# A ViT tower layer on one core: lead maxima inside the emptying local pipeline, and expert rounds in three tile shapes

## The chip, the cores and the metric

One core of a Trainium2 chip runs the kernel. The metric is the device time of one execution in microseconds (us). The time before is the median of three runs.

## What is computed

The input is x (4 images, 64 channels, 56 x 56). The reference cut to what matters (h has 4 x 3136 tokens of 64 numbers):

```
h = windowed attention of x                # local: 4x4 windows, 8 heads, shifted by 2
q, k, v = n @ Wq.T, n @ Wk.T, n @ Wv.T     # n = layernorm(h), global: 3136 tokens per image
h = h + softmax(q @ k.T) * 64**-0.5 @ v
z = layernorm(h)
logits = mean of z over an image's tokens @ Wr + br    # router: two of 8 experts per image
top_w, top_i = the two largest of the balanced softmax
out = sum over the two: top_w * (gelu(z @ W1[e] + b1[e]) @ W2[e] + b2[e])
h = h + layernorm(out + z) * gamma + beta
```

The global attention needs the largest score of each query before it can take exponentials. The scores are n (Wq' Wk) n', so the kernel makes one 64 x 64 product of the two weights ("the weights' product"), splits it into three bf16 parts that add up to it, and multiplies the tokens by those.

## The kernel before, in words

The tokens are cut in tiles of 128; five tiles are a unit, 25 tiles (five units) an image, and there are 20 units. The work has three stages in one program, each engine with its own instruction list, and semaphores between them. PSUM has eight banks.

**Local stage** (lines 945 to 961 on PE, 736 to 741 on ScalarE, 1337 to 1389 on VectorE, 613 to 628 on GpSimd). It is a software pipeline: in round `it` each engine does stage z of unit `it - z`. The stages that matter here are the last: at stage 4 PE turns and projects the attention's output and VectorE adds the residual (`residual`), at stage 5 VectorE does the first part of a layer norm (mean removed, squared, summed, variance) and GpSimd the root, the scaling and the split into two fp16 halves (`root`, `scale_tokens`); at stage 6 PE turns these tokens into bank 2 (`tokens_turn`), and at stage 7 ScalarE copies bank 2 to `xt` (`tokens_t_copy`). So 28 rounds are run (20 units and 8 stages), though from round 24 on only stages 5 to 7 of the last units are left. The steps of the weights' product hang on the ends of rounds 21 to 24: `centre_weights` (21, VectorE), the product (21, PE, into bank 5), `product_max` (22, VectorE), a transpose of the maxima (22, PE, bank 6), `product_top` (23), its spreading by PE (23, bank 6) and `product_parts` (24).

At the end of the stage VectorE waits until all of `xt` is written, clears two buffers and signals `window_phase_done`; PE and ScalarE wait for that.

**Global stage**. `global_order` writes one list of steps that all engines follow. Q makes a unit's query products, M one 128 x 512 block pair of scores (two 128 x 512 matmuls, line 1000) whose row maxima VectorE takes with two reductions (line 1408), L the rest of the keys, T puts the maxima into the queries, E (line 1060) and the exponentials on ScalarE (line 773), V (line 1078) the weighted sum, F the end of a unit. The list begins with Q for unit 0, all 15 M of unit 0 and L: the lead maxima. Only then come the steps in which units overlap. `bank_order` gives each step one of seven banks (bank 4 holds the sums) by assumed times; a step waits for the last user of its bank.

**Experts** (lines 1121 to 1182). Per unit: `turn` transposes the unit's tokens to bank 0 (two 128 x 128 transposes and, for the fifth tile, two 64 x 64 matmuls with an identity), ScalarE copies them (line 791); `first` multiplies by W1 of both experts (line 1144, K = 64: a 64 x 128 tile of the array), ScalarE takes gelu (line 802); `second` multiplies by W2 (line 1155, a 128 x 64 tile); ScalarE copies (line 811); `turn_back` transposes back (again 128 x 128 and 64 x 64). A round of PE is first(u), turn(u+1), second(u-1), turn_back(u-2). VectorE then takes the layer norm's sums (lines 1553 to 1558), GpSimd the root (line 601, `root`), VectorE scales (line 1541, `norm_tail`), GpSimd applies gamma and adds h (lines 649 and 652, `out_rest`), and the sync engine's queue stores the unit. For the last unit VectorE does the last two steps. At units 2, 7 and 12 VectorE also prepares the next image's second weights (`weigh`). `keep_warm` multiplies for nothing to keep PE busy.

## Time and profile before

| | |
|---|---|
| median of 3 runs | 1016.24 us (1014.71 to 1019.44) |
| the profiled execution's own time | 1015.52 us |
| its span in the profile | 1013.7 us |
| PE busy | 936.5 us (92%) |
| VectorE, ScalarE, GpSimd busy | 750.1, 654.4, 215.0 us |
| TensorE's mean granted clock | 0.964 of full speed |

A profile shows one execution. Busy time counts an engine's instructions; idle time of an engine costs something only where it lies on the chain that ends last. PE stands for TensorE's matmuls, PEld for its weight loads, DVE for VectorE, ACT for ScalarE, POOL for GpSimd, SP for the sync engine. L1408 is line 1408. A row of a timeline shows start, length, engine, line, operation, what it writes and reads, how many, and in brackets how long the engine was idle before it and what ended that. Banks 3 and 4 are named "banks", the others "bank".

### The profile page before, as it was taken

To read this page: it belongs to the slowest core of one execution; us is meant where nothing else is said; L and a number is where in the kernel's file an instruction comes from. 1 tells how busy PE (TensorE), PEld (TensorE's weight loads), DVE (VectorE), ACT (ScalarE), POOL (GpSimd) and SP (SyncE) were. 2 spreads that over 40 slices of the span, in tenths; PEclk is the share of its full clock that TensorE was granted. 3 is DMA by queue.
4 is the path that set the end of the run, shared out by engine and by line. 5 is a ranking of instruction groups with operands and counts; after the bars stand their busy time and mean duration, and the time that the engine had idled before them with its cause. 6 is when DMAs were issued, how large, how long until landed. Compare 5 with 4: busy or idle time off the path is not lost.

```text
span 1013.7 us, 29036 instructions
## 1 busy us (share of the span) xinstructions
PE 936.5 (92%) x11923; PEld 606.7 (60%) x11923; DVE 750.1 (74%) x1588; ACT 654.4 (65%) x1428; POOL 215.0 (21%) x287
## 2 busy tenths in 40 slices
PE   4689999857999999999999999999999999999992
PEld 3567777623566666666666666666666666765551
DVE  6479999978776778777877787778777786324775
ACT  3578988713666666667666666666666666736671
POOL 3346765540000000000000000000000000101785
PEclk9799999966999999999999999999999999989996
DMA  9550000000000000000000000000000000001333
GB/s 155 70 67 4 4 4 4 4 2 1 2 1 2 2 2 1 2 2 2 2 1 3 1 2 1 2 2 2 2 2 2 2 1 2 2 1 43 77 91 91
DMA packets 48746, 16.71 MB, mean 16 GB/s; under 512 B 44200, under 2 KB 48360, under 8 KB 48616
## 3 DMA queue, kind: packets, MB, share of 16 engines
q1 hardware_dynamic: 48192, 14.28, 8.6%
q8 instruction: 95, 1.56, 0.7%
q10 hardware_dynamic: 424, 0.58, 0.2%
q14 instruction: 35, 0.29, 0.1%
HBM read 11.51 MB, written 6.49 MB: 18 GB/s over the span
## 4 chain that ended last, share of the span: by engine, by line
PE 83%; DVE 6%; issue 3%; ACT 3%; SPq 2%; POOL 2%; DMA 1%; ACTq 0%; POOLq 0%; DVEq 0%
PE banks L1078 26%; PE bank L1060 23%; PE bank L1000 5%; PE banks L1060 3%; PE bank L1155 2%; PE banks L1000 2%; ACT scr L720 2%; PE bank L909 2%; PE banks L872 2%; DVE scr L1408 2%; PE bank L1144 1%; PE bank L884 1%; PE bank L927 1%; PE banks L895 1%; PE banks L1144 1%
## 5 line engine op out<-in xcount | busy, mean ns | idle before, releaser
L773 ACT ACTIVATE scr<-bank,sc 128x320 f32<-128x320 f32 (+1 forms) x856 | 385.3, 541 | 162.2 <-PE bank L1060 156.9
L1408 DVE TENSOR_REDUCE scr<-bank 128x1 f32<-128x512 f32 x500 | 314.5, 683 | 27.4 <-PE bank L1000 22.7
L1078 PE MATMUL banks<-scr,xv 128*64 128x320 f32 (+1 forms) x1920 | 303.8, 430 | 0.0
L1060 PE MATMUL bank<-scr,xt 128*64 128x320 f16 (+1 forms) x3424 | 278.3, 298 | 0.4 <-DVE scr L1420 0.4
L1060 PEld LDWEIGHTS bank<-scr,xt 128*64 128x64 f16 x3424 | 193.4, 110 | 71.8 <-issue 14.7
L601 POOL TENSOR_TENSOR ln_s<-ln_s,nhalf 128x5 f32<-128x5 f32 x50 | 60.0, 1201 | 565.6 <-DVE ln_s L1206 494.3
L1078 PEld LDWEIGHTS banks<-scr,xv 128*64 128x64 f32 x1920 | 129.9, 137 | 67.7 <-issue 9.9
L1000 PE MATMUL bank<-xt,scr 64*128 64x512 f16 x500 | 94.3, 393 | 5.9 <-DVE scr L1408 5.3
L1408 DVE TENSOR_REDUCE scr<-banks 128x1 f32<-128x512 f32 x100 | 68.5, 685 | 27.8 <-PE bank L1000 27.1
L1333 DVE TENSOR_SCALAR scr<-scr,cs 128x320 f32<-128x320 f32 x160 | 72.4, 500 | 1.3 <-ACT scr L699 1.3
L1436 DVE RECIPROCAL scr<-bank 128x3 f32<-128x3 f32 (+1 forms) x39 | 6.7, 172 | 89.2 <-PE bank L1036 89.2
L720 ACT ACTIVATE scr<-banks 32x640 f32<-32x640 f32 x80 | 55.6, 694 | 9.2 <-PE bank L909 6.9
L1000 PEld LDWEIGHTS bank<-xt,scr 64*128 64x128 f16 x500 | 23.1, 94 | 59.9 <-ACT scr L773 35.9
L773 ACT ACTIVATE scr<-banks,sc 128x320 f32<-128x320 f32 (+1 forms) x104 | 55.9, 538 | 2.4 <-PE banks L1060 2.3
L634 POOL TENSOR_TENSOR h<-h,ber 128x320 f32<-128x320 f32 x20 | 17.3, 866 | 155.3 <-DVE xw L1212 155.3
L1060 PE MATMUL banks<-scr,xt 128*64 128x320 f16 (+1 forms) x416 | 45.2, 296 | 0.0
L1000 PE MATMUL banks<-xt,scr 64*128 64x512 f16 x100 | 39.4, 394 | 1.2 <-DVE scr L1408 1.2
L884 PE MATMUL bank<-scr 128*32 128x128 f32 x800 | 30.6, 286 | 7.7 <-issue 7.5
L758 ACT ACTIVATE scr<-banks 128x320 f32<-128x320 f32 (+1 forms) x20 | 8.6, 432 | 40.8 <-PE banks L1074 40.8
L909 PE MATMUL bank<-scr 128*32 128x72 f32 x1600 | 32.0, 229 | 2.6 <-issue 2.6
L802 ACT ACTIVATE scr<-bank,scr 128x320 f32<-128x320 f32 x40 | 21.3, 532 | 18.8 <-PE banks L1144 18.8
L574 POOL TENSOR_TENSOR scr<-scr 128x640 f32<-128x640 f32 x20 | 26.2, 1310 | 33.7 <-DVE scr L1305 33.0
(235 smaller groups left out, 1318.7 us busy)
## 6 DMA issues: line engine op xcount, KB each, us to landing
scr<-in_x SPq DMA_DIRECT2D x6, 756.0 KB, 8.3
tokens<-scr SPq DMA_DIRECT2D x20, 160.0 KB, 2.1
out<-tokens SPq DMA_DIRECT2D x52, 56.0 KB
scr<-in_experts SPq DMA_DIRECT2D x8, 129.0 KB, 2.1
scr<-in_x SPq DMA_DIRECT2D x2, 476.0 KB, 7.9
scr<-in_x SPq DMA_DIRECT2D x2, 280.0 KB, 6.2
cs<-in_cst ACTq DMA_DIRECT2D x1, 342.0 KB, 4.4
wt<-in_wts SPq DMA_DIRECT2D x1, 299.0 KB, 4.1
```

What stands on the lines that cost most here:

```text
L574: g.tensor_tensor(s, s, bc(mx.rearrange("p (n o) -> p n o", o=1), [128, UT * NH, WT]), ALU.subtract).then_inc(S["scores_shifted"], 1)
L601: g.tensor_tensor(y, var, nhalf[:, :], ALU.pow).then_inc(S["root_ready"], 1)
L720: a.activation(vb[u % 2][r, :, 16 * q:16 * q + 16].rearrange("p (i n) c -> p i n c", i=2), two[r, :].rearrange("p (i n) -> p i n", i=2)[:, ...
L773: a.activation(p32[g % NP][:, HF * hf:HF * hf + half(i)], out_bank("E", i, k, hf)[:, 0:half(i)], ACT.Exp, scale=sc[:, 1:2]).then_inc(S["ex ...
L802: a.activation(hs[u % 2][k][:, HF * side:HF * side + HF], bank[2 + n][:, 0:HF], ACT.Gelu, bias=chosen[:, bk_, X_B1:X_B1 + 1])\
L884: l = t.matmul(bank[5 + tt // 4][32 * q:32 * q + 32, tt % 4 * 128:tt % 4 * 128 + 128], qb[u % 2][:, p, :], km[:, p, :, :], start=True, sto ...
L909: l = t.matmul(bank[0][32 * q:32 * q + 32, tt * (C + NH):(tt + 1) * (C + NH)], pts[:, p, WT * w:WT * w + 2 * WT], vb[u % 2][:, w0 + w, :], ...
L1000: t.matmul(pair[side][:, 0:KC], qh[i % 3][r, tt * 128:tt * 128 + 128], xt[r, c0:c0 + KC], start=True, stop=True).then_inc(S["job_computed" ...
L1060: l = t.matmul(bk_[64 * side:64 * side + 64, 0:n], xt[:, c0:c0 + 64], q[i % 3][:, n * hf:n * hf + n], start=j == 0, stop=j == 1)
L1078: l = t.matmul(bank[4][64 * hf:64 * hf + 64, 0:half(i)], xv[:, kt, :], p32[s % NP][:, HF * hf:HF * hf + half(i)], start=k == 0, stop=k == ...
L1333: v.tensor_scalar(km[:, :, hh, :], halves(kk), cs[:, C_HEAD + hh:C_HEAD + hh + 1], None, ALU.mult).then_inc(S["key_head_masked"], 1)
L1408: v.tensor_reduce(mxk[i % 2][:, n // NKC, k:k + 1], out_bank("M", i, n, side)[:, 0:KC], AX.X, ALU.max).then_inc(S["job_used"], 1)
```

## The change

Local stage: every engine but GpSimd now runs 24 rounds. What was left of the last rounds becomes steps in the list of the global stage, behind lead maxima of unit 0: N behind the second M (VectorE's part of round 24), X behind the sixth and the tenth (PE's `tokens_turn` of units 18 and 19). ScalarE copies the tokens of unit 17 right after its rounds and those of units 18 and 19 after the first query copies. `bank_order` keeps bank 2 out of use until the last X. The waits for the whole of `xt` go; PE waits instead for the events that freed the other banks. The steps of the weights' product move to rounds 19 to 23 and use bank 1, and `product_max` and `product_top` move from the end of a round to behind `normed_out`.

Experts: the fifth tile's two matmuls have K = 128 (a 128 x 64 tile, with 64 columns of the identity moving) and are put beside `second`, which has that shape; the 128 x 128 transposes of both directions stand together; the tokens are turned two units ahead, and ScalarE's copy moves behind `sums_copy`.

```diff
@@ global_order
-            work = [("Q", 0, 0), ("Q", 0, 1)] + [("M", 0, n) for n in range(PAIRS)] + [("L", 0, 0)]
+            work = [("Q", 0, 0), ("Q", 0, 1)]
+            for n in range(PAIRS):
+                work += [("M", 0, n)] + {1: [("N", UNITS - 1, 0)], 5: [("X", UNITS - 2, 0)], 9: [("X", UNITS - 1, 0)]}.get(n, [])
+            work += [("L", 0, 0)]
@@ bank_order
+            free[2] = math.inf
...
+                if kind == "N":
+                    dve += 1900
+                    continue
+                if kind == "X":
+                    if i == UNITS - 1:
+                        free[2] = pe + 2500
+                    continue
@@ scalar
-            for it in range(UNITS + STAGES):
+            for it in range(UNITS + 4):
...
+            tokens_t_copy(UNITS - 3)
             a.wait_ge(S["product_part_ready"], 3)
...
                 if kind == "Q":
                     q_high(i, n)
+                    if (i, n) == (0, 1):
+                        tokens_t_copy(UNITS - 2)
+                        tokens_t_copy(UNITS - 1)
...
             input_t_copy(0)
+            input_t_copy(1)
             for u in range(UNITS):
                 hidden(u)
-                if u + 1 < UNITS:
-                    input_t_copy(u + 1)
                 if u >= 1:
                     sums_copy(u - 1)
+                if u + 2 < UNITS:
+                    input_t_copy(u + 2)
@@ tensor
-                if it == UNITS + 1:
+                if it == UNITS:
                     t.wait_ge(S["glob_weights_centred"], 3)
+                    t.wait_ge(S["keys_biased"], UNITS)
...
+                elif it == UNITS + 1:
+                    t.wait_ge(S["product_max_ready"], 1)
...
                 elif it == UNITS + 2:
-                    t.wait_ge(S["product_max_ready"], 1)
...
-            t.wait_ge(S["tokens_t_copied"], UNITS)
+            t.wait_ge(S["win_out_picked"], UNITS)
+            t.wait_ge(S["residual_ready"], UNITS + 1)
+            t.wait_ge(S["scores_max_ready"], 2 * UNITS)
+            t.wait_ge(S["probs_t_copied"], UNITS)
...
+                if k == 2 and k not in last_use:
+                    t.wait_ge(S["tokens_t_copied"], UNITS)
...
+            def turn_last(u):
+
+                if u >= 1:
+                    t.wait_ge(S["expert_input_t_copied"], u)
+                for side in range(2):
+                    r = slice(64 * side, 64 * side + 64)
+                    t.matmul(bank[0][r, 256:HF], x3[:, u * UT + 4, :], ident[:, r], start=True, stop=True)
...
-                for side in range(2):
-                    r = slice(64 * side, 64 * side + 64)
-                    l = t.matmul(bank[0][r, 256:HF], x3[r, u * UT + 4, :], cs[r, C_ID + 64 * side:C_ID + 64 * side + 64], start=True, stop=True)
...
+                    t.matmul(bank[6 + u % 2][r, 256:HF], ys[u % 2][:, 256:HF], ident[:, r], start=True, stop=True)
...
-            turn(0)
+            for u in range(2):
+                turn_last(u)
+                turn(u)
             for u in range(UNITS + 2):
                 if u < UNITS:
                     first(u)
-                if u + 1 < UNITS:
-                    turn(u + 1)
+                if u + 2 < UNITS:
+                    turn_last(u + 2)
                 if u == 0:
                     keep_warm(bank[7], 10)
                 if 1 <= u <= UNITS:
                     second(u - 1)
                 if u >= 2:
+                    turn_back_last(u - 2)
                     turn_back(u - 2)
+                if u + 2 < UNITS:
+                    turn(u + 2)
@@ vector
                 if uo is not None:
                     normed_out(uo, scaled)
+                if it == UNITS + 1:
+                    product_max()
+                elif it == UNITS + 2:
+                    product_top()
...
-                if it == UNITS + 1:
+                if it == UNITS - 1:
                     centre_weights()
-                elif it == UNITS + 2:
-                    product_max()
                 elif it == UNITS + 3:
-                    product_top()
-                elif it == UNITS + 4:
                     product_parts()
 
-            v.wait_ge(S["tokens_t_copied"], UNITS)
+            for it in range(UNITS + 4):
+                local_round(it)
             v.wait_ge(S["win_out_ready"], UNITS)
...
+                elif kind == "N":
+                    local_round(UNITS + 4)
                 elif kind == "V" and i >= 1:
                     r, k = divmod(n, GROUP)
+                    if (i, n) == (1, GROUP):
+                        v.wait_ge(S["tokens_scaled"], UNITS)
```

## Rows read from the trace of the kernel before

**Rows 1.** Busy time of each engine by stage: PE, PEld, DVE, ACT, POOL, clock, DMA.
```profile
204.60:217.90 13.30, 4.23 (x41) 2.77 (x42) 8.16 (x25) 2.60 (x4) 8.96 (x13) 0.73 0.01 1
...
217.90:241.60 23.70, 14.20 (x71) 4.51 (x71) 21.54 (x39) 1.75 (x4) 0.00 (x0) 0.50 0.00 1
...
241.60:898.00 656.40, 656.31 (x7183) 411.57 (x7183) 485.47 (x959) 442.91 (x1035) 38.85 (x38) 1.00 0.01 2
...
918.00:991.00 73.00, 72.93 (x538) 38.19 (x538) 48.07 (x112) 51.10 (x117) 47.60 (x46) 1.00 0.29 72
```

**Rows 2.** The chain that ended last, 170 to 260 us: start, length, what.
```profile
217.90 1.82 PE bank L989 x12
...
220.90 18.02 DVE scr L1408 x30
```

**Rows 3.** Timeline of DVE, 176 to 222 us: start, length, what, [idle before].
```profile
184.73 0.41 DVE L1320 RECIPROCAL scr<-bank 128x40 f32<-128x40 f32 x1 [0.93 <-PE bank L909]
...
198.25 0.52 DVE L1228 TENSOR_SCALAR wq<-wq 64x64 f32<-64x64 f32 x2
...
199.93 0.39 DVE L1320 RECIPROCAL scr<-bank 128x40 f32<-128x40 f32 x1
...
203.64 0.21 DVE L1236 TENSOR_SCALAR wvx<-bank 128x64 f32<-128x64 f32 x1
...
204.61 0.40 DVE L1320 RECIPROCAL scr<-bank 128x40 f32<-128x40 f32 x1
...
208.75 0.27 DVE L1244 TENSOR_REDUCE sc<-bank 1x1 f32<-1x128 f32 x1
...
209.99 0.49 DVE L1363 TENSOR_TENSOR ln_c<-h,ln_s 128x320 f32<-128x320 f32 x1 [0.80 <-POOL xv L584]
...
211.77 0.15 DVE L1250 COPY sc<-bank 128x1 f32<-128x1 f32 x1
...
213.65 0.68 DVE L1254 CAST a<-an 128x128 bf16<-128x128 f32 x1
...
217.43 0.09 DVE L1393 MEMSET scr<- 128x32 f32 x1 [3.09 <-ACT xt L711]
```

**Rows 4.** Busy time of each engine, the microsecond in which TensorE's clock rises.
```profile
244.00:245.00 1.00, 1.00 (x10) 0.68 (x8) 0.09 (x1) 0.99 (x3) 0.00 (x0) 0.56 0.00 0
```

**Rows 5.** Timeline of PE, one round of the experts.
```profile
935.87 0.53 PE L1144 MATMUL bank<-scr 64*128 64x320 f32 x1
...
937.15 0.44 PE L1127 MATMUL bank<-cs,xw 128*128 128x128 f32 x2
937.52 0.33 PE L1130 MATMUL bank<-cs,xw 64*64 64x64 f32 x4
937.78 1.30 PE L1155 MATMUL bank<-scr 128*64 128x320 f32 x8
939.01 0.44 PE L1165 MATMUL bank<-cs,scr 128*128 128x128 f32 x2
939.38 0.33 PE L1168 MATMUL bank<-cs,scr 64*64 64x64 f32 x4
939.64 0.53 PE L1144 MATMUL bank<-scr 64*128 64x320 f32 x1
```

**Rows 6.** Timeline of POOL, the experts: its roots for units 0, 2, 17 and 19.
```profile
930.35 1.18 POOL L601 TENSOR_TENSOR ln_s<-ln_s,nhalf 128x5 f32<-128x5 f32 x1 [24.08 <-DVE ln_s L1558]
...
938.96 1.29 POOL L601 TENSOR_TENSOR ln_s<-ln_s,nhalf 128x5 f32<-128x5 f32 x1 [1.81 <-DVE ln_s L1558]
...
994.83 1.36 POOL L601 TENSOR_TENSOR scr<-scr,nhalf 128x5 f32<-128x5 f32 x1
...
1001.49 1.18 POOL L601 TENSOR_TENSOR scr<-scr,nhalf 128x5 f32<-128x5 f32 x1
```

**Rows 7.** Line 1556, DVE: shortest, median and longest in ns.
```profile
L1556 DVE TENSOR_TENSOR ln_q<-ln_c x10: 491/604/1022, 929.0 to 994.7; 128x320 f32<-128x320 f32 x10
```

**Rows 8.** The costliest groups: a line's busy time, mean, idle time before.
```profile
L652 POOL TENSOR_TENSOR scr<-scr,h 128x320 f32<-128x320 f32 x19 | 18.6, 976 | 1.5
```

More of the change, by code:

```diff
@@ L943, in tokens_turn @@
                 l.then_inc(S["tokens_transposed"], 1)
-            for it in range(UNITS + STAGES):
+            for it in range(UNITS + 4):
                 for stage, work in ((4, out_turn), (1, queries), (3, probs_turn), (0, keys), (6, tokens_turn), (4, project),
@@ L1093, in _ @@
                     max_rows(i, n)
-                else:
+                elif kind == "F":
                     finish(i)
+                elif kind == "X":
+                    tokens_turn(i)
             def keep_warm(bk_, n):
@@ L1157, in second, with turn_back_last @@
                 l.then_inc(S["expert_sums_ready"], 1)
-            def turn_back(u):
+            def turn_back_last(u):
                 t.wait_ge(S["expert_sums_copied"], u + 1)
@@ L1163, in turn_back @@
                     t.wait_ge(S["expert_out_read"], u - 1)
-                for j in range(2):
-                    t.transpose(bank[6 + u % 2][:, 128 * j:128 * j + 128], ys[u % 2][:, 128 * j:128 * j + 128], ident)
                 for side in range(2):
                     r = slice(64 * side, 64 * side + 64)
-                    l = t.matmul(bank[6 + u % 2][r, 256:HF], ys[u % 2][r, 256:HF], cs[r, C_ID + 64 * side:C_ID + 64 * side + 64], start=True, stop=True)
+                    t.matmul(bank[6 + u % 2][r, 256:HF], ys[u % 2][:, 256:HF], ident[:, r], start=True, stop=True)
+            def turn_back(u):
+                for j in range(2):
+                    l = t.transpose(bank[6 + u % 2][:, 128 * j:128 * j + 128], ys[u % 2][:, 128 * j:128 * j + 128], ident)
                 l.then_inc(S["expert_out_ready"], 1)
-            turn(0)
+            for u in range(2):
+                turn_last(u)
+                turn(u)
             for u in range(UNITS + 2):
@@ L1235, in product_max @@
                 v.wait_ge(S["glob_products_ready"], 2)
-                ch(v.tensor_scalar(wvx[:, 0:64], bank[5][:, 128:192], float(C) ** -0.5, None, ALU.mult))
+                ch(v.tensor_scalar(wvx[:, 0:64], bank[1][:, 128:192], float(C) ** -0.5, None, ALU.mult))
                 ch(v.tensor_tensor(wvx[:, 64:66], cs[:, C_ID + 63:C_ID + 65], cs[:, C_ID + 127:C_ID + 129], ALU.add))
-                ch(v.tensor_copy(an[:, :], bank[5][:, 0:128]))
+                ch(v.tensor_copy(an[:, :], bank[1][:, 0:128]))
                 v.tensor_reduce(sc[:, 0:1], an[:, :], AX.X, ALU.max, apply_absolute_value=True).then_inc(S["product_max_ready"], 1)
@@ L1243, in product_top @@
                 v.wait_ge(S["glob_products_ready"], 3)
-                ch(v.tensor_reduce(sc[0:1, 3:4], bank[6][0:1, 0:128], AX.X, ALU.max))
+                ch(v.tensor_reduce(sc[0:1, 3:4], bank[1][0:1, 192:320], AX.X, ALU.max))
                 v.tensor_scalar(sc[0:1, 3:4], sc[0:1, 3:4], 1e-30, None, ALU.max).then_inc(S["product_max_ready"], 1)
@@ L1249, in product_parts @@
                 v.wait_ge(S["glob_products_ready"], 4)
-                ch(v.tensor_copy(sc[:, 1:2], bank[6][:, 128:129]))
+                ch(v.tensor_copy(sc[:, 1:2], bank[1][:, 320:321]))
                 ch(v.reciprocal(sc[:, 2:3], sc[:, 1:2]))
@@ L1336, in _, with local_round @@
             c3_, q3_ = tk(ln_c[:, :]), tk(ln_q[:, :])
-            for it in range(UNITS + STAGES):
+            def local_round(it):
                 uo, us, ul, uk = (unit_of(it, z) for z in (4, 2, 5, 1))
@@ L1380, in _ @@
                     residual(uo)
-                if it == UNITS + 1:
+                if it == UNITS - 1:
                     centre_weights()
-                elif it == UNITS + 2:
-                    product_max()
                 elif it == UNITS + 3:
-                    product_top()
-                elif it == UNITS + 4:
                     product_parts()
-            v.wait_ge(S["tokens_t_copied"], UNITS)
+            for it in range(UNITS + 4):
+                local_round(it)
             v.wait_ge(S["win_out_ready"], UNITS)
```

15 lines of the change are left out of this document (7 added, 8 removed).

## The prediction

> **What bounds the kernel now.** I read the busy times by stage first. PE is full from 241.6 to 898 us (656.31 of 656.40) and from 918 to 991 (72.93 of 73.00); it is not from 204.6 to 241.6, where it is busy 4.23 and then 14.20 us and its clock falls to 0.50 [rows 1]. The change works on this hole and on the expert rounds, so these two are costed; the stretch between them only as a risk.
>
> The chain of waits through the hole shows two pieces: the queries' product begins at 217.90, and from 220.90 thirty reductions of VectorE follow one another for 18.02 us, 0.60 each [rows 2]. So the lead maxima are bound by VectorE, and ahead of them the pipeline empties: VectorE waits 3.09 us, up to 217.43, for the copy of the last tokens [rows 3].
>
> In the experts a PE round is 939.64 - 935.87 = 3.77 us [rows 5]. But GpSimd's root of the last unit stands at 1001.49, seven us after PE's last round, and that of unit 17 at 994.83: 3.33 us a unit when PE no longer sets the pace [rows 6]. GpSimd is a second bound close behind PE.
>
> **The change, part by part.**
>
> 1. *Product steps moved.* `centre_weights` costs 199.93 - 198.25 = 1.68 us and goes to the end of round 19. The next VectorE instruction sat idle 0.93 us there [rows 3], so rounds 20 and 21 come about 0.7 later. `product_max` (204.61 - 203.64 = 0.97) goes into the middle of round 21, and waits there for PE's product, which PE does only after that round's last scores: perhaps 0.5 more, at the head of everything that VectorE still has in that round. Round 21 loses the 1.68 in exchange (1.68 against 0.7 + 0.97 + 0.5: +0.5), round 22 loses the 0.97 at its end. Its instructions for PE are the same ones on an emptier engine: nothing. `product_top` (0.27 and a second, smaller one, from 208.75 [rows 3]: 0.45 together) goes ahead of round 22's norm, so GpSimd gets the tokens of unit 17 later by that, and PE's projection of unit 19, which stands behind their transposes, too. I take a last residual 0.45 us later than before, that is 209.2 instead of 208.75. Bounds: 0 (all of it in idle time) and 1.5 (the delays of rounds 20 and 21 come through as well).
>
> 2. *The emptying.* Behind the residual comes `product_parts`: from 211.77 to the end of the last copy at 214.33, 2.56 us [rows 3]. It now runs beside GpSimd's scaling of unit 18. Its last copy took 0.68 us where such copies stood beside a GpSimd instruction, so I add 0.6 (bounds 0 and 1.5). Then the two memsets and the handover, 217.90 - 217.43 = 0.47. Queries start at 209.2 + 2.56 + 0.6 + 0.5 = 212.9 instead of 217.90: **-5.0**, between -6.1 (no delay, no contention) and -3.1 (1.5 for each, less some idle).
>
> 3. *N, X and the copies.* N is serial with the reductions, as VectorE is the bound: 211.77 - 209.99 = 1.78 us [rows 3], so **+1.8**. PE's two turns hide in its idle time (14.20 busy of 23.70 [rows 1]), as do ScalarE's copies (1.75 of 23.70). X of unit 19 needs N (about 219.2 us on the new clock) and GpSimd's 4.2 us behind it: 223.4; it stands behind the tenth M, which PE reaches at about 225, as it runs three pairs ahead of reductions of 0.60. Two us of room; if it is late, PE stands, and VectorE has three pairs to go on with. The DMA that moves each image's last value rows (line 510) follows the last tokens and is needed only in the fourth image's last step. Six banks instead of seven in the lead cost nothing, as three pairs ahead are enough.
>    The lead comes out 5.0 - 1.8 = **3.2 us earlier** (bounds 1.3 and 4.4).
>
> 4. *Clock.* PE's clock is 0.50 through the whole lead and rises just before 245, where the exponentials' matmuls begin at 241.6 [rows 1, 4]. The new lead is as thin for PE, so I take the same loss: 0.
>
> 5. *Global stage.* The list without N and X is the old one. Worked through, the plan gives every later step the same predecessor in its bank (1,677 of 1,700 writes; the others are unit 0's lead and the last F); only the banks' numbers change. 0.
>
> 6. *Expert rounds.* The stretch of L1130 is 0.26 us for 4 passes of 64 columns, two sides at once (128 columns in a row); that of L1155 is 1.23 for 8 passes of 320 (1280 in a row) [rows 5]. The difference gives 0.97 / 1152 = 0.84 ns a column and leaves 0.15 us in each: the price of a change of tile shape. L1144 takes 1.28 = 1.08 + 0.20, two transposes 0.37 = 0.15 + 0.22. The round had six shapes and has three: 0.20 + 1.08 (first), 0.15 + 0.11 + 1.08 + 0.11 (128 x 64), 0.15 + 0.22 + 0.22 (128 x 128) = 3.32, 0.45 less. The 0.11 for a small piece in its new shape has no row of its own; its ends are 0.11 and the old 0.26, so a round lies between 3.32 and 3.62. I take the low end, since L1155 in that shape goes by columns. ScalarE has 51.10 us in 73.00 [rows 1], 2.64 a round, and its new order leaves each copy a round of time: hidden.
>
> 7. *GpSimd takes over.* PE alone would give 19 x 0.45 = 8.5 us. But roots now come every 3.33 to 3.4 us at best; I take 3.35. The first root comes 1.0 earlier (two to three shorter rounds), at 929.4 on the old clock. The first two roots were 938.96 - 930.35 = 8.6 us apart [rows 6], 1.9 over two such steps, for `weigh` at unit 2 and PE's longer rounds; without these 1.5 is left. At units 7 and 12 VectorE will be ahead, so 0.6 each. Last root: 929.4 + 19 x 3.35 + 1.5 + 1.2 = 995.8, against 1001.49: **-5.7**. What follows (scaling, gamma, h, two stores) is unchanged. Bounds: GpSimd at 3.6 gives -1; GpSimd not a bound at all gives -8.5.
>    GpSimd and VectorE hinder each other here: line 1556 takes 0.49 us alone and up to 1.02 beside GpSimd [rows 7]. The Trainium skill (SBUF — State Buffer, "two separate sides") says more: that a GpSimd instruction and a VectorE one with two inputs in SBUF exclude each other for their whole length. By that the sum of both would set the unit.
>
> **Sum.** -3.2 - 5.7 = -8.9 on the profiled execution's own 1015.52: 1006.6. The median of the runs is 0.72 above that execution, so 1007.3 us.
>
> **Rivals.**
> - *A. The shared port sets the unit in the experts.* A unit's GpSimd work (1.18 for the root [rows 6], and lines 649 and 652, of one size, 0.98 with their waits, 0.86 without [rows 8]: 2.9) and VectorE's two two-input instructions (0.49 each) would add to 3.9 us if none ran beside another, over PE's 3.77, and the experts gain nothing but their start (1.0): 1012.0. Against it: two units took 1001.49 - 994.83 = 6.66 us [rows 6]. This is the rule cited above, and the row at the end disagrees with its strict form. 0.08.
> - *B. PE stays the bound in the experts* and GpSimd keeps up, by falling into the gaps of VectorE: -8.5 instead of -5.7: 1004.5. For it: GpSimd's three instructions alone are 2.9. 0.12.
> - *C. The clock stays up.* The idle time ahead of the queries is shorter. At full clock the queries' product (1.82 us [rows 2]) takes half, and the 3.3 us before the rise save 1.7: 2.6 in all, 1004.7. Against it: the maxima leave PE mostly idle and the clock was 0.50 all through them [rows 1]. The Trainium skill (TensorE: Matmul & The Clock Gate, "HAM oscillation") says that idle time between bursts brings the clock down; by it the long thin lead alone would do so, and the row agrees. 0.08.
> - *D. The emptying isn't hidden.* X of unit 19 comes late, or the product steps delay rounds 20 to 23 by their full 3.1 us: the lead gives 0 to 1: 1010. 0.09.
> - *E. Slower.* The global stage has no slack: PE is busy 656.31 of 656.40 us [rows 1]. If the start's new timing makes PE wait in each unit for two reductions that it did not wait for (0.60 each), 19 units cost 22.8: 1030. It decides from 0.74 us a unit, (1021.3 - 1007.3) / 19. Against it: order and predecessors are the same. 0.03.
>
> **How the numbers follow.** The forecast has 0.60. A difference under 0.5% (5.1 us) is about what a measurement of this kernel can tell from no change; so faster means under 1011.2. The forecast, B, C and most of D are there; A is not, nor the forecast's worst corner (lead 1.3, experts 1: 1014). Faster 0.86, same 0.11, slower 0.03. The range takes in B and C with their own spread below and D and A above: 1002.5 to 1012.0.
>
> **What would show it.** Right: queries' product starts near 213, thirty reductions with one gap of 1.8 us in them, the exponentials start near 238.4; expert rounds of 3.3 to 3.4 us with three shapes, no idle time of GpSimd between roots except at the start, ScalarE never ahead of PE in the chain. Step 1 is wrong if the last residual is after 210.3; 3 if PE waits for GpSimd inside the lead; 6 if a round with GpSimd out of the way is above 3.5; 7 if roots come at PE's pace or at 3.6 and more; 5 if PE shows idle time between 240 and 895.

## The result, and the profile after

Four runs of the changed kernel have a median of 1006.37 us (1003.52 to 1007.92), against 1016.39 before (the three runs named above and a fourth): ratio 0.9907, 95% interval 0.9878 to 0.9935. The forecast was 1007.3 with a range of 1002.5 to 1012.0. The profiled execution took 1006.3 us with a span of 1004.5. So the total came out 0.9 us from the forecast, but by luck: the parts did not, and errors in both directions cancelled. The experts gave 8.2 us where 5.7 were forecast, and the lead about 1.0 where 3.2 were.

To compare two executions stage by stage I align them at an instruction ahead of everything that the change touches: VectorE's variance of unit 14 (182.53 us before, 181.17 after). The 1.36 us that the new execution is ahead there can't come from the change: in the twelve profiled executions whose code is the same up to there it stood anywhere from 179.36 to 182.91 us. The columns of the table are the differences of four starts: unit 19's residual, the first matmul of the queries' product, the first matmul of the exponentials; and the time from the experts' first matmul (line 1144 before, 1171 after) to the end of the span.

| us | variance 14 to residual 19 | residual 19 to queries | queries to exponentials | variance 14 to exponentials | experts to the end |
|---|---|---|---|---|---|
| before | 25.83 | 9.55 | 23.72 | 59.10 | 95.66 |
| after | 28.67 | 4.08 | 25.37 | 58.12 | 87.44 |

Between these two stretches lie the global stage (657.01 before, 657.34 after) and the router (19.43 and 20.45).

**The hole ahead of the queries.** Busy times of the stretches before the queries' product, of the lead, of the global stage and of the experts in the kernel after, in the columns of [rows 1]:

```profile
200.00:213.92 13.92, 7.12 (x119) 6.03 (x117) 8.60 (x24) 3.01 (x5) 8.30 (x11) 0.84 0.00 1
213.92:239.29 25.37, 15.40 (x93) 5.47 (x93) 23.11 (x44) 3.15 (x6) 3.55 (x6) 0.50 0.01 1
239.29:896.60 657.31, 656.79 (x7185) 412.06 (x7187) 485.38 (x959) 442.71 (x1036) 38.78 (x38) 1.00 0.01 2
917.10:990.00 72.90, 67.88 (x558) 40.21 (x558) 50.52 (x126) 53.79 (x118) 54.93 (x53) 0.98 0.33 81
```

The lead is as thin for PE as before, at half clock, and the global stage is as full (656.79 of 657.31). In the experts PE is no longer full, and GpSimd has risen from 47.60 to 54.93 us, as more units pass in 73 us. VectorE's rows, which answer to [rows 3], show what happened to the local stage's end (timeline of VectorE, kernel after):

```profile
193.63 0.22 DVE L1271 TENSOR_SCALAR wvx<-bank 128x64 f32<-128x64 f32 x1 [0.47 <-PE bank L972]
...
194.61 0.88 DVE L1329 TENSOR_TENSOR scr<-bank,bias 128x512 f32<-128x512 f32 x2
...
197.57 0.60 DVE L1417 TENSOR_SCALAR ln_s<-ln_s 128x5 f32<-128x5 f32 x1
...
204.15 0.22 DVE L1347 TENSOR_SCALAR ln_s<-bank,wt 128x5 f32<-128x5 f32 x1 [1.86 <-PE bank L943]
...
206.54 0.41 DVE L1355 RECIPROCAL scr<-bank 128x40 f32<-128x40 f32 x1 [1.77 <-PE bank L925]
...
209.84 0.48 DVE L1348 TENSOR_TENSOR h<-bank,wt 128x320 f32<-128x320 f32 x1
210.24 0.15 DVE L1285 COPY sc<-bank 128x1 f32<-128x1 f32 x1
...
213.25 0.23 DVE L1289 CAST a<-an 128x128 bf16<-128x128 f32 x1
```

From the residual at 209.84 on, the hole is what the prediction said: `product_parts` from 210.24 to 213.48, two memsets, queries at 213.91; the wait of 3.09 us is gone. But the residual itself is late. `product_max` waits 0.47 us for PE and works until 194.61, all of it ahead of unit 16's norm, whose variance (197.57) is 16.40 us behind unit 14's, in place of 14.67 (at unit 17's variance, a round later, the delay is down from 1.73 to 0.65). Two waits of 1.86 and 1.77 us for PE follow that were not there before. PE's side of them (timeline of PE, kernel after):

```profile
199.66 0.55 PE L934 MATMUL bank<-cs,scr 128*128 128x128 f32 x3 [2.05 <-DVE scr L1363]
...
202.26 0.45 PE L955 MATMUL bank<-id,scr 128*128 128x128 f16 x5 [1.50 <-POOL scr L605]
202.55 1.56 PE L943 MATMUL bank<-wt,scr 128*128 128x130 f32 x6
204.04 2.39 PE L925 MATMUL bank<-scr 128*32 128x72 f32 x80
```

PE stood 2.05 us for VectorE's scaled output, which the same delay held up, and 1.50 us for GpSimd's last step on unit 16 (line 605, released by that variance). `tokens_turn` of unit 16, which waits for it, stands in PE's list ahead of the projection of unit 18 (line 943) and the weighted values of unit 19 (line 925). And these ran at half clock: in the 3.4 us from 202.6 the granted clock was low, so line 943 took 1.56 us and line 925 2.39. The kernel before had the same two in 0.89 and 1.53 (timeline of PE, kernel before, lines 927 and 909):

```profile
202.17 0.89 PE L927 MATMUL bank<-wt,scr 128*128 128x130 f32 x6
202.99 1.53 PE L909 MATMUL bank<-scr 128*32 128x72 f32 x80
```

**N in the lead.** The chain of waits of the kernel after answers to [rows 2]:

```profile
213.91 1.83 PE bank L1011 x12
...
217.51 1.88 DVE scr L1445 x3
219.38 0.41 DVE ln_c L1403
...
220.86 0.17 DVE ln_s L1417
221.03 15.54 DVE scr L1445 x26
```

The thirty reductions have one gap, from 219.38 to 221.03: 1.65 us for N. No wait of PE for GpSimd stands in it, so X is hidden.

**The experts.** One round of PE, kernel after, as in [rows 5] (rows of line 1171 in between left out):

```profile
943.23 0.53 PE L1171 MATMUL bank<-scr 64*128 64x320 f32 x1
...
944.50 0.34 PE L1151 MATMUL bank<-cs,xw 128*64 128x64 f32 x4
944.67 1.25 PE L1182 MATMUL bank<-scr 128*64 128x320 f32 x8
945.75 0.28 PE L1193 MATMUL bank<-cs,scr 128*64 128x64 f32 x4
945.96 0.44 PE L1198 MATMUL bank<-cs,scr 128*128 128x128 f32 x2
...
946.55 0.53 PE L1171 MATMUL bank<-scr 64*128 64x320 f32 x1
```

946.55 - 943.23 = 3.32 us in place of 3.77. GpSimd's timeline, kernel after, as in [rows 6] (roots of units 0 and 2, two further on with one instruction between them, and unit 19):

```profile
928.39 1.18 POOL L612 TENSOR_TENSOR ln_s<-ln_s,nhalf 128x5 f32<-128x5 f32 x1 [24.14 <-DVE ln_s L1599]
...
936.57 1.28 POOL L612 TENSOR_TENSOR ln_s<-ln_s,nhalf 128x5 f32<-128x5 f32 x1 [1.81 <-DVE ln_s L1599]
...
943.15 1.18 POOL L612 TENSOR_TENSOR ln_s<-ln_s,nhalf 128x5 f32<-128x5 f32 x1
...
945.24 1.07 POOL L663 TENSOR_TENSOR scr<-scr,h 128x320 f32<-128x320 f32 x1
946.39 1.18 POOL L612 TENSOR_TENSOR scr<-scr,nhalf 128x5 f32<-128x5 f32 x1
...
992.43 1.18 POOL L612 TENSOR_TENSOR scr<-scr,nhalf 128x5 f32<-128x5 f32 x1
```

Root 0 to root 19 takes 992.43 - 928.39 = 64.04 us (71.15 before): 4.92 at `weigh` of unit 2, and then (992.43 - 936.57) / 17 = 3.29 a unit, or (64.04 - 4.92) / 18 = 3.28 over all steps but that one, with 3.24 (946.39 - 943.15) where GpSimd never waits. The preparations at units 7 and 12 leave no mark.

### The profile page after: what moved, and what is told of

Same layout as the page of the kernel before. It is cut to its first block, busy times and chain, and to the rows that moved or that the text cites. A ratio compares the mean times of both kernels' runs of the same rounds, so it can differ in the third digit from the quotient of the medians.

```text
span 1004.5 us, 29039 instructions
## 1 busy us (share of the span) xinstructions
PE 928.3 (92%) x11923; PEld 608.8 (61%) x11923; DVE 745.8 (74%) x1588; ACT 655.4 (65%) x1428; POOL 213.5 (21%) x287
## 3 DMA queue, kind: packets, MB, share of 16 engines
q8 instruction: 95, 1.56, 0.7%
## 4 chain that ended last, share of the span: by engine, by line
PE 82%; DVE 7%; issue 3%; ACT 3%; SPq 2%; POOL 2%; DMA 1%; ACTq 0%; DVEq 0%; POOLq 0%
PE banks L1100 26%; PE bank L1082 22%; PE bank L1022 7%; PE banks L1082 4%; ACT scr L731 2%; PE bank L1182 2%; PE bank L925 2%; DVE scr L1445 2%; PE banks L888 2%; PE bank L1011 2%; PE bank L1171 1%; DVE scr L1368 1%; PE bank L943 1%; PE banks L1171 1%; PE banks L1096 1%
## 5 line engine op out<-in xcount | busy, mean ns | idle before, releaser
L785 ACT ACTIVATE scr<-bank,sc 128x320 f32<-128x320 f32 (+1 forms) x816 | 369.0, 540 | 139.6 <-PE bank L1082 134.7
L1445 DVE TENSOR_REDUCE scr<-bank 128x1 f32<-128x512 f32 x517 | 325.0, 683 | 51.2 <-PE bank L1022 43.1
L1082 PE MATMUL bank<-scr,xt 128*64 128x320 f16 (+1 forms) x3264 | 270.4, 298 | 0.4 <-DVE scr L1457 0.4
L1082 PEld LDWEIGHTS bank<-scr,xt 128*64 128x64 f16 x3264 | 185.2, 110 | 68.0 <-issue 14.9
L785 ACT ACTIVATE scr<-banks,sc 128x320 f32<-128x320 f32 (+1 forms) x144 | 77.8, 541 | 25.8 <-PE banks L1082 25.2
L1473 DVE RECIPROCAL scr<-bank 128x2 f32<-128x2 f32 (+1 forms) x33 | 5.7, 172 | 84.4 <-PE bank L1058 84.4
L1082 PE MATMUL banks<-scr,xt 128*64 128x320 f16 (+1 forms) x576 | 63.7, 300 | 0.0
L1445 DVE TENSOR_REDUCE scr<-banks 128x1 f32<-128x512 f32 x83 | 56.7, 683 | 4.1 <-PE bank L1022 4.0
L1082 PEld LDWEIGHTS banks<-scr,xt 128*64 128x64 f16 x576 | 32.7, 111 | 12.1 <-ACT scr L785 2.4
L1022 PE MATMUL banks<-xt,scr 64*128 64x512 f16 x83 | 32.7, 394 | 1.7 <-DVE scr L1445 1.2
```

The lines of the kernel that those rows point to most:

```text
L785: a.activation(p32[g % NP][:, HF * hf:HF * hf + half(i)], out_bank("E", i, k, hf)[:, 0:half(i)], ACT.Exp, scale=sc[:, 1:2]).then_inc(S["ex ...
L1022: t.matmul(pair[side][:, 0:KC], qh[i % 3][r, tt * 128:tt * 128 + 128], xt[r, c0:c0 + KC], start=True, stop=True).then_inc(S["job_computed" ...
L1082: l = t.matmul(bk_[64 * side:64 * side + 64, 0:n], xt[:, c0:c0 + 64], q[i % 3][:, n * hf:n * hf + n], start=j == 0, stop=j == 1)
L1445: v.tensor_reduce(mxk[i % 2][:, n // NKC, k:k + 1], out_bank("M", i, n, side)[:, 0:KC], AX.X, ALU.max).then_inc(S["job_used"], 1)
```

## The experiments

Each kernel is the kernel after, or the kernel of an earlier experiment, with one edit. "Lead" is short for variance 14 to exponentials, "end" for experts to the end. All executions have the global stage at 656.0 to 657.3 us, so it is not told again. Each ratio is to runs of the kernel before made alongside (for e1 to e12 their medians are 1014.25 to 1015.66 us), so kernels of different rows are compared by their ratios.

| | edit | median us | ratio to before, interval | lead | end |
|---|---|---|---|---|---|
| after | the change | 1006.37 | 0.9907 (0.9878 to 0.9935) | 58.12 | 87.44 |
| e1 | lead part alone | 1014.81 | 1.0009 (0.999 to 1.0027) | 57.82 | 95.59 |
| e2 | experts' part alone | 1006.61 | 0.9926 (0.9901 to 0.9951) | 58.32 | 87.51 |
| e3 | product steps at the ends | 1001.24 | 0.9867 (0.984 to 0.9895) | 55.22 | 87.50 |
| e4 | N ahead of the queries | 1003.28 | 0.9892 (0.9867 to 0.9916) | 57.50 | 87.45 |
| e5 | e3 and e4 | 999.29 | 0.9845 (0.9828 to 0.9862) | 53.55 | 88.92 |
| e6 | no gamma on GpSimd | 1002.62 | 0.9886 (0.9864 to 0.9908) | 58.61 | 84.68 |
| e7 | old tile shapes, new order | 1011.07 | 0.9965 (0.9942 to 0.9987) | 58.08 | 92.35 |
| e8 | e5, PE fillers, one a pair | 998.45 | 0.9851 (0.9827 to 0.9875) | 53.38 | 87.55 |
| e9 | e5, `centre_weights` early | 1000.69 | 0.9854 (0.9828 to 0.9879) | 52.93 | 87.53 |
| e10 | e9, PE fillers, four a pair | 1001.36 | 0.9857 (0.9841 to 0.9874) | 52.30 | 87.74 |
| e11 | e5, one `weigh` early | 1001.97 | 0.9868 (0.9838 to 0.9899) | 53.82 | 87.97 |
| e12 | e5, all `weigh` early | 1001.02 | 0.9864 (0.9843 to 0.9885) | 53.56 | 87.51 |

**e1 and e2, each part alone.** e1 takes the whole diff but the expert hunks, e2 the expert hunks alone.

> The lead and the emptying as changed, the experts as before. Stretches: L is from VectorE's variance of unit 14 (round 19) to the first matmul of the exponentials (59.1 us before, 58.1 after), X from the first multiplication by W1 to the end (95.6 before, 87.4 after). Theory 'the experts carry it' : L 58.1, X 95.6, in all 1 us under the kernel before, so no difference that the runs can tell. Rival 'the profile of after fell badly in the lead and it is worth the 3.2 us of the prediction': L 55.9, total 1013.

> Only the experts as changed. Theory 'the experts carry it': L 59.1, X 87.4, total about 8 us under before, near 1008. Rival 'the two parts help each other': X above 88.5. Its local stage is that of before, so it also shows by how much the start of round 19 differs between executions of the same code (1.35 us between the profiles of before and after).

The lead's part alone gives nothing that a measurement can tell, the experts' part alone 0.74%, 7.5 us. In the traces the end is 8.15 us shorter with e2 and the same with e1. The lead of e2, whose code there is that of before, is 58.32, so equal code scatters by 0.8 us in this stretch; e1 and after are 57.82 and 58.12. Within this the two parts are independent.

**e3, the product's steps at the ends of rounds again.**

```diff
-                if it == UNITS + 1:
-                    product_max()
-                elif it == UNITS + 2:
-                    product_top()
...
                 if it == UNITS - 1:
                     centre_weights()
+                elif it == UNITS + 1:
+                    product_max()
+                elif it == UNITS + 2:
+                    product_top()
```

> As after, with VectorE's product_max and product_top at the ends of rounds 21 and 22 instead of behind normed_out. Theory 'late norm': what ate the lead's gain is that product_max, waiting for PE and ahead of the scores and of unit 16's norm, made GpSimd's tokens of unit 16 late, PE stood still for them, and its clock fell to half before the last projection; so here unit 16's variance comes about 1.4 us earlier, PE's clock stays at 1.0 until the queries, and L falls by 2 to 3 us, to 55.1 to 56.1. Rival 'the place of the product steps doesn't matter, the emptying is bound by GpSimd's norm of the last units anyway': L stays within 0.5 of 58.1.

The lead is 55.22, 2.90 shorter than after, and by the two ratios the kernel is 0.40% or 4.1 us faster; the trace accounts for 2.9 of it, the rest is left to scatter (the intervals of the two ratios, 0.28% and 0.27% wide on each side, allow it). The variance of unit 16 is 14.97 behind that of unit 14, 1.43 less, the 0.47 + 0.97 of `product_max`. PE's timeline in e3 at the place shown above:

```profile
200.95 0.45 PE L955 MATMUL bank<-id,scr 128*128 128x128 f16 x5 [0.18 <-POOL scr L605]
201.24 0.89 PE L943 MATMUL bank<-wt,scr 128*128 128x130 f32 x6
202.06 1.53 PE L925 MATMUL bank<-scr 128*32 128x72 f32 x80
```

The idle time is 0.18 in place of 1.50, and the clock held until 206.8. So a delay of 1.4 us on VectorE, in the middle of a round, became 2.7 at the residual (26.00 in place of 28.67): it came back as a wait of PE, and behind that wait the clock fell. The other executions agree. In the five with these steps in the middle of a round (after, e1, e4, e6, e7) the clock falls 19.2 to 21.4 us behind unit 14's variance, and the residual comes 28.38 to 30.30 behind it; in the five with the steps at the ends (e3, e5, e8, e11, e12) it falls 24.7 to 27.0 behind it, and the residual comes at 25.72 to 26.42. `product_max` and `product_top` were moved together, so their shares weren't tried apart; the trace gives `product_top` 0.4 us.

**e4, N where VectorE waits anyway.**

```diff
-            work = [("Q", 0, 0), ("Q", 0, 1)]
+            work = [("N", UNITS - 1, 0), ("Q", 0, 0), ("Q", 0, 1)]
...
-                ... {1: [("N", UNITS - 1, 0)], 5: ...
+                ... {5: ...
```

> As after, with N (VectorE's last local round) at the head of the list, ahead of the first query step, instead of behind the second M. VectorE stands idle there for 1.77 us while PE makes the queries and ScalarE copies them. Theory 'N is serial only where it stands': its 1.64 us disappear, the exponentials start 1.5 us earlier after the queries' product (25.4 us in after, 23.9 here). Rival 'N must wait there, for GpSimd or PE': 25.4 stays or grows.

VectorE stood 1.77 us between its memsets and the first query copy in after; N fits there. From the queries to the exponentials e4 takes 23.72 us, as before, 1.65 less than after. The stretch ahead of it was longer in this execution, as the clock was low for 17.1 us from 200.0 (residual at 30.30 in place of 28.67); the code is the same there.

**e5, both.**

The edits of e3 and e4 together.

> Both parts together: the maxima's steps of the weights' product stand again at the ends of VectorE's rounds (as in the run with the late norm mended) and N stands at the head of the global list, where VectorE waits for the queries anyway. Theory 'two separate serial pieces': the first gave back 2.9 us between the 14th variance and the first exponentials' matmul, the second takes 1.65 off the stretch from the queries' product to that matmul (23.72 in place of 25.37), so variance to exponentials is 53.6 (55.22 - 1.65), and the whole kernel is about 1.6 us faster than with the first alone: 999.6. Rival 'N delays the queries': N at the head of the list pushes the queries' low part back, or moves the clock's fall forward, and the stretch is 55 or more; the time 1001 to 1003.

53.55 was forecast as 53.6, and 999.29 as 999.6. This is the version that beats both kernels: 1.55% under before, with an interval that doesn't touch that of after. Its end of 88.92 is 1.4 longer than in e3 at the same code: the experts' first matmuls took 0.87 us in place of 0.50, at half clock, and the first root came 12.75 us behind the first matmul in place of 11.32. VectorE's timeline in e5, with N filling the wait:

```profile
209.81 0.19 DVE L1431 MEMSET scr<- 128x160 uint32 x1
210.04 0.49 DVE L1399 TENSOR_TENSOR ln_c<-h,ln_s 128x320 f32<-128x320 f32 x1
...
211.71 0.49 DVE L1438 TENSOR_TENSOR scr<-bank,scr 128x320 f16<-128x320 f32 x1
```

**e6, GpSimd relieved.** The multiplication by gamma is left out for units 0 to 18.

```diff
                 y3 = tk(y2[u % 2])
-                ch(g.tensor_tensor(y3, y3, bc(gar[:, :]..., ALU.mult))
```

> The kernel after, but GpSimd leaves out the multiplication by gamma for units 0 to 18 (0.86 us each, so the output of these units lacks it). Theory 'GpSimd sets the end of the experts': VectorE no longer waits for roots in the last units, its sums of unit 19 stand right behind those of unit 18, the last root comes 3 to 4 us earlier (root 0 to root 19 60 to 61 us in place of 64.04) and the router's first matmul to the end takes 83.5 to 84.5 in place of 87.44; in the middle roots come at PE's pace, 3.32. Rival 'PE sets it': root 0 to root 19 shrinks by less than 1 us. Rival 'the port': VectorE's instructions in the experts get shorter as well and roots come closer than 3.32 in the middle.

The end is 2.76 us shorter than after, less than the 3 to 4 expected, and no more than that for 16.3 us (19 x 0.86) taken off GpSimd. Root 0 to root 19 takes 61.32, where 60 to 61 was expected, and 2.09 of the 2.72 us lie in the last two steps (2.29 and 2.28 in place of 3.33), after PE's last `first`. In the middle GpSimd now waits, and roots come 3.34 apart, PE's pace (timeline of GpSimd, e6):

```profile
956.58 1.29 POOL L612 TENSOR_TENSOR scr<-scr,nhalf 128x5 f32<-128x5 f32 x1 [1.22 <-DMA tokens<-scr]
...
959.92 1.29 POOL L612 TENSOR_TENSOR ln_s<-ln_s,nhalf 128x5 f32<-128x5 f32 x1 [1.22 <-DVE ln_s L1598]
```

So in the kernel after GpSimd and PE have nearly the same pace (3.29 and 3.32), and GpSimd sets the end because it is behind PE in the last units. In the kernel after it falls behind at unit 2 and hardly works this off; whether the end would come earlier without the gap at unit 2 is tried in e11 and e12.

**e7, the old tile shapes in the new order.** The fifth tile's two pairs of matmuls have K = 64 again:

```diff
-                    t.matmul(bank[0][r, 256:HF], x3[:, u * UT + 4, :], ident[:, r], ...
+                    t.matmul(bank[0][r, 256:HF], x3[r, u * UT + 4, :], cs[r, C_ID + 64 * side:C_ID + 64 * side + 64], ...
```

> The kernel after, with the fifth tile's matmuls in their old form (K = 64, a 64 x 64 tile) at their new places in the order. Theory 'each change of tile shape costs 0.15 us': a PE round has five shape changes instead of three (64 x 128, 64 x 64, 128 x 64, 64 x 64, 128 x 128) and takes 3.32 + 2 x 0.15 = 3.62; root 0 to root 19 takes 19 x 3.62 = 68.8 less some 1.5 for the short rounds at the ends: 67 to 69 in place of 64.04, the kernel 3 to 5 us slower than after. Rival 'the order and running two units ahead did it': rounds stay near 3.32 to 3.4 and the time at that of after. Rival 'K = 64 itself is dear': rounds at 3.77 or more, as in the kernel before.

Rounds are 3.62 and root 0 to root 19 is 68.45, inside 67 to 69; by the ratios the kernel is 0.58% or 5.9 us slower than after (4.7 by the medians, 4.9 at the end in the trace). Timeline of PE, e7:

```profile
942.80 0.53 PE L1171 MATMUL bank<-scr 64*128 64x320 f32 x1
...
944.08 0.33 PE L1151 MATMUL bank<-cs,xw 64*64 64x64 f32 x4
944.34 1.30 PE L1182 MATMUL bank<-scr 128*64 128x320 f32 x8
945.57 0.33 PE L1193 MATMUL bank<-cs,scr 64*64 64x64 f32 x4
945.83 0.44 PE L1198 MATMUL bank<-cs,scr 128*128 128x128 f32 x2
...
946.42 0.53 PE L1171 MATMUL bank<-scr 64*128 64x320 f32 x1
```

Beside the round of after: line 1182 starts 0.26 behind line 1151 in place of 0.17, line 1193 1.23 behind it in place of 1.08, and line 1198 0.26 in place of 0.21. With two changes of shape more the round is 0.30 us longer, as at 0.15 each, and the order alone saves one (3.77 to 3.62). The new order and the turning two units ahead were not tried apart.

**e8, PE kept busy for nothing.** Added to e5: ten matmuls of 320 columns ahead of the queries, one behind each pair of the lead. The two expectations below, of e8 and of e10, say twelve and two; the kernel that ran has ten and one, 25 in its trace.

```diff
+            lead_warm(10)
             t.wait_ge(S["product_part_ready"], 3)
...
                     q_max(i, n)
+                    if i == 0:
+                        lead_warm(1)
```

> The version with both parts, and PE kept busy for nothing with matmuls of 320 columns into bank 4: twelve ahead of the queries' product (it stood idle 4.02 us there) and two behind each pair of the lead maxima. The predicted rival C priced a clock that stays up at 2.6 us. Theory 'the clock is worth that': the half-clock stretch (34.1 us long) ends before the last pairs, the queries' product takes 0.9 to 1.8 us, the matmuls ahead of the exponentials run at full clock, and the kernel is 1.5 to 2.6 us faster than the version with both parts alone, about 997.5. Rival 'the fillers are in the way': at half clock two fillers (0.54) and a pair (0.9) take 1.44 against 1.2 for the two reductions, so PE becomes the bound of the lead: up to 3.6 us slower, 1003. Rival 'nothing there is bound by PE': within 0.5 us.

0.8 us faster than e5 by the medians, with overlapping intervals; not a difference. The clock rose at 211.1, fell again at 221.4, when PE had been busy 5.93 of the 9.00 us up to 221.0, and came back at 235.1. From the first reduction to the exponentials e5 and e8 take 20.74 us, both. With one filler a pair in place of two, the rival of fillers in the way at half clock was not put to the test.

**e9, `centre_weights` in round 5.** The edit to e5:

```diff
-                if it == UNITS - 1:
+                if it == STAGES - 3:
                     centre_weights()
```

> The version with both parts (the maxima's steps at the ends, N at the head), and centre_weights at the end of VectorE's round 5 in place of round 19: there VectorE stood idle 2.56 us, in the rounds behind 19 it hardly did. Theory 'the residual is late by what VectorE does in rounds 19 to 22': its 2.03 us (181.47 to 183.50 in the version without this) go, some 0.5 of it comes back as waits for PE in rounds 22 and 23, so from the 14th variance to the 16th 13.0 to 13.9 us in place of 14.97 and to the first exponentials' matmul 52.0 in place of 53.55 (51.5 to 52.6); the kernel 1 to 2 us faster than without it, about 997.8. Rival 'PE sets these rounds': the last residual comes no more than 0.3 us earlier and the stretch stays at 53.3 or more; no difference in time.

Variance 14 to 16 is 14.19, to the exponentials 52.93, outside the 51.5 to 52.6 that I gave: of the 2.03 us some 0.6 arrive. VectorE waits 0.94 us for PE in round 20 in their place. The time shows nothing. Neither theory had it: both engines set these rounds in turn. Whether the new place in round 5 costs something there stays open: variance 14 stood at 181.71 in e9 and at 183.93 in e10, the latter later than in any execution without that edit.

**e10, on e9**, with twelve matmuls, `lead_warm(12)`, and four behind each pair, `lead_warm(4)`, at the places of e8.

> The version with centre_weights in round 5, and PE kept busy for nothing: twelve matmuls of 320 columns ahead of the queries' product and four (before: two) behind each pair of the lead maxima. With two the clock rose at 211.1, fell again at 221.4 and came back at 235.1, and between the first pair and the exponentials' matmul it made no difference (20.74 both times). Theory 'the maxima hide the clock, its price is at the two ends': with four PE has 0.45 + 0.56 of 1.2 us, the clock stays up from about 210 to 895, the stretch from queries' product to the exponentials' matmul stays near 23.5, and only the first 2.4 us of the exponentials' matmuls are at full speed: 0.8 to 1.5 us faster than without fillers, about 996.7. Rival 'PE is in the way': until the clock rises four fillers and a pair take 2.0 us against 1.2 for the two reductions, 0.8 lost for each pair: 1 to 3 us slower than without. The predicted rival C (2.6 for a clock that stays up) would need 995.2.

Windows of the kernel e10, in the columns of [rows 1]: the queries, the lead from its first reduction on, the first exponentials' matmuls.

```profile
213.17:215.50 2.33, 1.80 (x18) 1.09 (x18) 2.23 (x6) 0.77 (x2) 0.56 (x1) 1.00 0.00 0
215.50:236.24 20.74, 17.02 (x137) 7.47 (x135) 20.58 (x39) 2.28 (x4) 2.99 (x6) 1.00 0.01 3
236.24:240.00 3.76, 3.76 (x32) 2.66 (x34) 2.46 (x4) 2.95 (x6) 0.00 (x0) 0.55 0.00 0
```

The clock is up through the lead, and the lead still takes 20.74 us. From the queries' first matmul to the first reduction e10 takes 2.33 us in place of e9's 2.98, 0.65 less. Then PE waits for the last maxima (2.63 and 0.93 us, no fillers there), the clock falls for 3.4 us at 236.2, and the gain that was expected at the exponentials is not had. The lead as a whole is 0.63 shorter, and the time shows nothing.

**e11 and e12, the experts' preparations moved.** In e11 `weigh(1)` stands behind `weigh(0)`, ahead of the first unit; in e12 all four do:

```diff
-            weigh(0)
+            for b in range(B):
+                weigh(b)
...
-                if u // UPB + 1 < B and u % UPB == 2:
-                    weigh(u // UPB + 1)
```

> The version with both parts (centre_weights where the change put it), and the second image's weights prepared right behind the first image's, where VectorE stood idle 9 us ahead of its first sums, and no more at unit 2, where GpSimd's roots stood 4.91 us apart. Theory 'GpSimd works off a lag that the start left': the gap at unit 2 becomes 3.3, the roots then follow PE's rounds of 3.32 or GpSimd's own 3.29, root 0 to root 19 takes 62.4 to 63.0 in place of 64.04, and the kernel is 1.0 to 1.6 us faster, about 998. Rival 'PE has the lag too' (PE's rounds set the end, the gap at unit 2 is absorbed): root 0 to root 19 shortens by less than 0.4 us.

> The version with both parts, and the weights of all four images prepared ahead of the first unit, none inside the experts' rounds. With only the second image's moved, the 4.91 us between two roots went from unit 2 to unit 7 (4.88), and root 0 to root 19 stayed at 64.25. Theory 'one preparation costs its 1.6 us, and the lag that it leaves hides the later ones': now no gap is above 3.5, the roots follow at 3.3 to 3.4, and root 0 to root 19 takes 62.8 to 63.6 in place of 64.04; of the gap's 1.6 us up to a half is taken by GpSimd's own pace, and the kernel is 0.4 to 1.2 us faster than the version with both parts, less than the timing can tell. Rival 'GpSimd's own pace takes it all': root 0 to root 19 is 63.8 or more.

In e11 the long gap moved from unit 2 to unit 7 (4.88 us) and root 0 to root 19 took 64.25, not the 62.4 to 63.0 expected. In e12 the gap is gone, and it still takes 64.00: the rival held there. Neither shows in the time. GpSimd's timeline, e12, in the middle:

```profile
954.37 1.28 POOL L612 TENSOR_TENSOR scr<-scr,nhalf 128x5 f32<-128x5 f32 x1 [0.17 <-DVE scr L1598]
955.63 0.86 POOL L660 TENSOR_TENSOR scr<-scr,gar 128x320 f32<-128x320 f32 x1
956.57 1.00 POOL L663 TENSOR_TENSOR scr<-scr,h 128x320 f32<-128x320 f32 x1
957.73 1.29 POOL L612 TENSOR_TENSOR ln_s<-ln_s,nhalf 128x5 f32<-128x5 f32 x1 [0.17 <-DVE ln_s L1598]
```

and VectorE's in the same stretch:

```profile
955.48 0.49 DVE L1593 TENSOR_TENSOR ln_c<-bank,xw 128x320 f32<-128x320 f32 x1 [0.86 <-PE bank L1198]
956.00 0.83 DVE L1596 TENSOR_TENSOR ln_q<-ln_c 128x320 f32<-128x320 f32 x1
```

Without a lag VectorE's square begins at 956.00 inside line 660 (955.63 to 956.49) and takes 0.83 us in place of 0.49; GpSimd then waits 0.17 for the variance behind it, and a unit takes 3.36. With the lag, in the kernel after, a unit from root to root takes 3.24 without such a wait. The difference is the root's, 1.28 in place of 1.18: line 663 takes 1.00 here and 1.07 there (0.86 in e6), and with the wait its step comes out the same. e11 has both paces in one execution: 3.36 to 3.37 a unit from unit 3 up to the gap at unit 7, 3.23 to 3.26 behind it (units 9 to 12). So what the smooth start saves, the slower pace takes back. That the pace hangs on how the two engines' instructions lie to each other fits these rows; why the root is longer was not isolated.

## Why the prediction was right, and where not

1. *Product steps moved*: this step failed. It gave +0.45 with 1.5 as its upper bound; measured from the unchanged work, the residual came 2.84 us later. The wait of 0.5 and the 0.97 were priced right, but set against the refund of 1.68 "in exchange" in round 21. That refund stands at the end of the round, and the variance that GpSimd and PE wait for stands in its middle: nothing of it has arrived there (1.73 late), and most of it a round later (0.65), when PE has already stood still. What the step left out is that PE's list puts unit 16's turn ahead of unit 18's projection, and that behind PE's waits the clock was low for 3.4 us (e3, with both steps at the ends, has 26.00: 2.7 of the 2.84 are theirs). My test, a residual after 210.3, was set on the absolute clock and could not see it: the instruction behind the residual, whose start was 208.75 before, began at 210.24, after a start of the kernel that was 1.36 ahead by chance.
2. *The emptying*: held. Residual to queries fell from 9.55 to 4.08, -5.47, as the step's parts have it (-5.0 with +0.45 taken off); `product_parts` took 3.24 against 3.16.
3. *N, X and the copies*: held. N cost 1.65 (1.8), X nothing. The lead in sum: +2.84 - 5.47 + 1.65 = -0.98 in place of -3.2, below its bound of 1.3. e1 says the same in time.
4. *Clock*: held for the lead (0.50), not for the local stage (point 1).
5. *Global stage*: held, 657.34 against 657.01.
6. *Expert rounds*: held, 3.32; e7's 3.62 is what 0.15 for a change of shape gives. The stretch in the 128 x 64 shape takes 945.96 - 944.50 = 1.46 us, against 0.15 + 0.11 + 1.08 + 0.11 = 1.45, so the assumed 0.11 for a small piece holds in the sum; its two small pieces can't be told from the change in it.
7. *GpSimd takes over*: held in kind (e6), mis-sized. First root 0.97 earlier (1.0), the extra at unit 2 was 1.57 (1.5). (The 8.6 us that the step calls the distance of the first two roots is that of roots 0 and 2, as its "two such steps" has it.) But the pace was 3.28 and not 3.35, 1.2 us over 18 steps, and the preparations at 7 and 12 cost 0 in place of 1.2, since GpSimd is behind after unit 2 (in e11, without the gap at unit 2, the one at 7 shows, 4.88). Together -8.1 at the last root in place of -5.7.

The rest of the span: global +0.33, router +1.02. The router's stretch has the same code everywhere. With the new lead it took 18.7 to 18.9 us in four executions (e5, e6, e8, e11) and 20.3 to 20.5 in eight, with the old one 19.43 and 18.88. One code gives both values, so the +1.02 is scatter at least in part; more than that two executions of the old lead can't tell. Start -1.36, lead -0.98, global +0.33, router +1.02, end -8.22 give the span's -9.2.

The rivals: A (shared port; the Trainium skill, SBUF — State Buffer, "two separate sides") is refuted in its strict form: a root of 1.18 us goes beside two-input instructions of VectorE, and a unit takes 3.24 us where the sum would be 3.9. The root at 943.15 in the kernel after took 1.18 with the square, at its 0.49, inside it. Between the gamma and add instructions and VectorE's square e12's rows come near it: each is longer by most of what it meets of the other, the square 0.34 of 0.49, the add 0.14 of 0.26. B's number (-8.5) came nearly true by another mechanism. C did not occur, and e10 puts its price at some 0.6 us instead of 2.6: of the 0.9 at the queries 0.65 is had, of the 1.7 ahead of the exponentials nothing, as behind PE's wait for the maxima the clock is down again. The Trainium skill (TensorE: Matmul & The Clock Gate, "HAM oscillation") names idle time between bursts as the cause; its own case has waits of some 3 to 5 us. e10's row agrees in kind, at shorter waits: 0.55 right behind 2.63 and 0.93 us. D was half true: the product's steps did come through, by 2.84 us. E did not occur.

## What to carry to other kernels

Work put into a round of a software pipeline is paid by whoever waits for what stands behind it in that round; a refund at the end of the same round doesn't count. Put it behind the last signal of the round, or into a wait (e5: 4.6 us of the lead for two edits that only move lines). When two engines have nearly the same pace, relieving one gives back only as much as it is behind the other (e6: 2.8 us for 16.3), and taking away what put it behind can give nothing, if its pace changes with it (e12): look at the gaps between its instructions, not at its share.

## What was not expected of the hardware

- Behind waits of 2.05 and 1.50 us (up to 202.26) the clock fell for 3.4 us, and two groups of matmuls were 1.5 us longer together. In e3, with 0.53 and 0.18 at the same places, it held there.
- GpSimd's pace over the same three instructions was 3.24, 3.33 (the last units) or 3.36 us a unit (e12), with other instructions of VectorE beside them; what sets it was not isolated.
- Fillers on PE raised the clock (0.50 to 1.00 through the lead, e10), and the total was no shorter.
- The start of the kernel differs by up to 3.6 us among executions of equal code (179.36 to 182.91 at the 14th variance), more than the lead's whole gain.
